# Mixer norm: reciprocal root moved from y to the rows of the output projection, gating of y moved between the taps

## The chip, the cores and the metric

The kernel runs on one core of a Trainium2 chip. The metric is the device time of one execution in microseconds (us), as the median of three runs. The engines are TensorE (PE; PEld are its weight loads), VectorE (DVE), ScalarE (ACT), GpSimd (POOL) and SyncE (SP), which issues the transfers.

## What is computed

Two decoder layers on x of 2 x 256 tokens and 512 features; each of six blocks ends in a residual sum and a layer norm. The change is in one of the blocks only, the mixer of the second layer. Cut to what matters here (H=64 heads of P=64, G=8 groups, I=4096, so a group has 512 features):

```
gate, hbc, dt = split(x @ in_proj_w.T)
xBC = silu(conv_bias + sum_k pad(hbc)[k:k+L] * conv_weight[:, k])      # K=4 taps
state = state * exp(dt*A) + dt*x * B ;  y = state . C + x * D           # per head
yg  = y.reshape(B, L, G, 512)
yn  = (yg * rsqrt(mean(yg*yg, -1) + EPS)).reshape(B, L, I) * norm_weight
out = (yn * silu(gate)) @ out_proj_w.T                                  # I -> 512
x   = layernorm(x + out)
```

The reciprocal root is one number for each token and group. The sum over a group's 512 features of the output projection is linear in it.

## The kernel before

`mixer_groups` does the mixer in eight turns, one for each group g of 512 features. A feature tile is 128 features (partitions) x 512 tokens. There are ten input tiles in a turn: B, C and four x tiles (`NX`=6, with the convolution) and four gate tiles (`CT`=4). Turn 0 is written out; turns 1 to 7 are one hardware loop. All engines follow an order written by hand and meet at semaphores.

**TensorE** in turn g: for each of the six convolution tiles a projection of 12 matmuls of 512 columns (`project_in`; three products for each of four blocks, since each operand is split into a rounded part and a rest), between them the matmuls that spread the cumulated decay over the rows (`broadcast_cum`, L944), and after the first tile `sum_squares(g - 1)`, L950: the sum over the partitions of the squares of the group before. Then three gate tiles, B times C (L1008, L1009), the transposes of x (L1021), the fourth gate tile, `project_out(g - 1)` (48 matmuls), and the products with the decay (L1037) that make y. The conv tiles use PSUM banks 0, 1, 2, 0, 1, 2, and the gate tiles banks 0 to 3, so tile j+3 waits until VectorE has done the three taps of tile j (`tapped`), for j = 0 to 5.

**ScalarE** makes the first tap of each tile (`tap0`, L1091), the exponentials of the decay (L1098), the reciprocal root (`rsqrt`, L1080 and L1082, as exp of -0.5 ln), the rounded part of y (`round_y`, L1086), SiLU, and the squares of y (L1131).

**VectorE** in turn g: three taps of tile 0 (L1183), then `norm_y(g - 1)` (L1169, four multiplications of y by the reciprocal root, which lies the same in every partition, tokens along the free axis), then the taps of tiles 1 to 5, cb and dtx (L1190, L1193), the decay products (L1201) with `add_out(g - 1)` between them (L1146, the projected output is added to x), y itself (L1207), the sum of the squares (L1152), and last `gate_y(g)`: four times y * norm weight * gate (L1158).

**GpSimd** splits weights (L91, L93): the ten input tiles of the next group, when each has been loaded, the rest of y for `project_out` (L1052) after the sixth, and last the output weights of its own group. **SyncE** issues a tile's load when TensorE has used that tile. After turn 7 VectorE does `norm_y` with the rests of y, and TensorE `project_last_out`, which waits first for the split output weights.

```
for j in range(NX):
    ...                                   # three taps of tile j
    if j == 0 and not first:
        norm_y(g - 1)
...
add_squares(g, CT - 1)
gate_y(g)
```

Of the kernel before, what the change touches and what calls it, by code (L numbers as in the profile page):

```python
# [20 lines left out]
ALU = mybir.AluOpType  # L21
ACT = mybir.ActivationFunctionType
AX = mybir.AxisListType

P = 128
B, S, SC, D = 2, 256, 512, 512
T = B * S
TT = T // P
# [12 lines left out]
H1, P1, N1, G1, KC = 64, 64, 128, 8, 4  # L41
HPG = H1 // G1
CT = HPG * P1 // P
# [38 lines left out]
def tensor_and_rest(nc, c, name, shape):  # L82

    at = -(-nc.sbuf_base // 32) * 32
    x = c.enter_context(nc.sbuf_tensor(name, shape, F32))
    return x, nc.alloc_sbuf_tensor_at(f"{name}_rest", shape, F32R, offset=at)
# [778 lines left out]
def mixer_groups(nc, m, ps, s, tables):  # L865
# [12 lines left out]
    with ExitStack() as c:  # L878
        sem = lambda n: c.enter_context(nc.semaphore(f"mx_{n}"))
        sb = lambda n, sh, dt=F32: c.enter_context(nc.sbuf_tensor(f"mx_{n}", sh, dt))  # L880
# [4 lines left out]
        y, y_rest = tensor_and_rest(nc, c, "mx_y", [P, CT, T])  # L885
        ssum = sb("ssum", [P, T])
        ysq, gate, y_hi = sb("ysq", [P, 2, T]), sb("gate", [P, CT, T]), sb("y_hi", [P, CT, T], F32R)
        rlog, rstd = sb("rlog", [P, T]), sb("rstd", [P, T])
        x_ready, gate_ready, bc_ready, exp_done = sem("x_ready"), sem("gate_ready"), sem("bc_ready"), sem("exp_done")
        tap0_done, tapped, xc_ready, gate_done = sem("tap0_done"), sem("tapped"), sem("xc_ready"), sem("gate_done")  # L890
        cb_ready, cb_done, xt_ready, dtx_done = sem("cb_ready"), sem("cb_done"), sem("xt_ready"), sem("dtx_done")
        m_done, y_ready, y_added, sq_done = sem("m_done"), sem("y_ready"), sem("y_added"), sem("sq_done")
        ssq_step, logged, rstd_ready = sem("ssq_step"), sem("logged"), sem("rstd_ready")
        gated, yn_done, out_ready = sem("gated"), sem("yn_done"), sem("out_ready")
        y_cut, y_split, sum_step = sem("y_cut"), sem("y_split"), sem("sum_step")
        block = c.enter_context(nc.Block())

# [27 lines left out]
        def _(pe):  # L925
# [21 lines left out]

            def sum_squares(g):
                pe.wait_ge(sum_step, (g + 1) * (CT - 1))
                pe.matmul(ps[:, 7], m.ones[:], ssum[:], start=True, stop=True).then_inc(ssq_step, 1)  # L950

            def project_last_out(g):

# [122 lines left out]
        @block.scalar  # L1076
        def _(act):
            def rsqrt(g):
                act.wait_ge(ssq_step, g + 1)
                act.activation(rlog[:], ps[:, 7], ACT.Ln, scale=1.0 / (HPG * P1), bias=m.eps[:]).then_inc(logged, 1)  # L1080
                act.wait_ge(logged, g + 1)
                act.activation(rstd[:], rlog[:], ACT.Exp, scale=-0.5).then_inc(rstd_ready, 1)  # L1082

            def round_y(g, k):
                act.wait_ge(yn_done, g * CT + k + 1)
                act.activation(y_hi[:, k], y[:, k], ACT.Copy).then_inc(y_cut, 1)  # L1086

            def turn(g, first):
                def tap0(j):
                    act.wait_ge(x_ready, g * NX + j + 1)  # L1090
                    act.activation(xc[:, j], ps[:, XB[j]], ACT.Identity,  # L1091
                                   bias=s.convb[:, bass.ds(g, 1), j], scale=s.convw[:, bass.ds(g, 1), j, KC - 1]).then_inc(tap0_done, 1)

                def exps(hh):
                    for b in range(B):
                        act.wait_ge(bc_ready, (g * HPG + hh) * B + b + 1)
                        for half, w in enumerate((slice(0, S), slice(S, REACH))):
                            last = act.activation(decay[:, hh, b, w], ps[:, (3, 6)[b], w], ACT.Exp,  # L1098
                                                  bias=s.ncum_tok[:, 2 * b + half, bass.ds(g * HPG + hh, 1)])
                        last.then_inc(exp_done, 1)  # L1100

                if not first:
                    act.wait_ge(y_added, g * CT)
                after, mid = (AFTER_FIRST, MIDWAY_FIRST) if first else (AFTER, MIDWAY)
                hh = 0
                for j in range(NX):
                    for h in range(hh, hh + mid[j]):
                        exps(h)
                    tap0(j)
                    if j == 0 and not first:  # L1110
                        rsqrt(g - 1)
                    for h in range(hh + mid[j], hh + after[j]):
                        exps(h)
                    hh += after[j]
                    if not first and j >= 3:
                        for k in ((0,), (1,), (2, 3))[j - 3]:
                            round_y(g - 1, k)
                act.preload_act_table_set(SILU)
                for j in range(NX):
                    act.wait_ge(tapped, 3 * (g * NX + j + 1))  # L1120
                    act.activation(xc[:, j], xc[:, j], ACT.Silu).then_inc(xc_ready, 1)
                for j in range(CT):
                    act.wait_ge(gate_ready, g * CT + j + 1)
                    if j == 0 and not first:
                        act.wait_ge(yn_done, g * CT)
                    act.activation(gate[:, j], ps[:, GB[j]], ACT.Silu).then_inc(gate_done, 1)
                for k in range(CT):
                    act.wait_ge(y_added, g * CT + k + 1)
                    if k >= 2:
                        act.wait_ge(sum_step, g * (CT - 1) + 1)  # L1130
                    act.activation(ysq[:, k % 2], y[:, k], ACT.Square).then_inc(sq_done, 1)  # L1131
                act.preload_act_table_set(EXP_LN)

            turn(0, True)
            with act.Fori(1, G1) as g:
                turn(g, False)
            rsqrt(G1 - 1)
            for k in range(CT):
                round_y(G1 - 1, k)

        @block.vector
        def _(dve):
            def add_out(g, i, banks=OB):
                dve.wait_ge(out_ready, g * TT + i + 1)
                dve.wait_ge(s.x_summed, g * TT + i + 1)
                dve.tensor_tensor(m.x[:, i], m.x[:, i], ps[:, banks[i]], ALU.add).then_inc(s.x_summed, 1)  # L1146

            def add_squares(g, k):
                dve.wait_ge(sq_done, g * CT + k + 1)
# [1 line left out]
                    dve.wait_ge(sum_step, g * (CT - 1) + k - 1)  # L1151
                dve.tensor_tensor(ssum[:], ysq[:, 0] if k == 1 else ssum[:], ysq[:, k % 2], ALU.add).then_inc(sum_step, 1)  # L1152

            def gate_y(g):

                dve.wait_ge(gate_done, (g + 1) * CT)
                for k in range(CT):
                    dve.scalar_tensor_tensor(out=y[:, k], in0=y[:, k], scalar=s.normw[:, bass.ds(g, 1), k], in1=gate[:, k],  # L1158
                                             op0=ALU.mult, op1=ALU.mult).then_inc(gated, 1)

            def rest_of_y(g, k):
                dve.wait_ge(y_cut, g * CT + k + 1)
                dve.tensor_tensor(y_rest[:, k], y[:, k], y_hi[:, k].bitcast(F32), ALU.subtract).then_inc(y_split, 1)

            def norm_y(g, last_group=False):
                dve.wait_ge(rstd_ready, g + 1)
                for k in range(CT):
                    dve.wait_ge(gated, g * CT + k + 1)
                    dve.tensor_tensor(y[:, k], y[:, k], rstd[:], ALU.mult).then_inc(yn_done, 1)  # L1169
                    if last_group and k > 0:  # L1170
                        rest_of_y(g, k - 1)
                if last_group:
                    rest_of_y(g, CT - 1)

            def turn(g, first):
                for j in range(NX):
                    acc = xc[:, j].rearrange("p (b t) -> p b t", b=B)
                    src = ps[:, XB[j]].rearrange("p (b t) -> p b t", b=B)
                    dve.wait_ge(tap0_done, g * NX + j + 1)
                    for n in range(1, KC):  # L1180
                        if n > 1:
                            dve.wait_ge(tapped, 3 * (g * NX + j) + n - 1)
                        dve.scalar_tensor_tensor(out=acc[:, :, n:], in0=src[:, :, 0:S - n],  # L1183
                                                 scalar=s.convw[:, bass.ds(g, 1), j, KC - 1 - n], in1=acc[:, :, n:],
                                                 op0=ALU.mult, op1=ALU.add).then_inc(tapped, 1)
                    if j == 0 and not first:
                        norm_y(g - 1)
                for b in range(B):
                    dve.wait_ge(cb_ready, g * B + b + 1)
                    dve.tensor_tensor(cb[:, b], ps[:, 4 + b, 0:REACH], s.reach[:], ALU.mult).then_inc(cb_done, 1)  # L1190
# [13 lines left out]
                for k in range(CT):  # L1204
# [3 lines left out]
                                             in1=ps[:, 4 + k % 2], op0=ALU.mult, op1=ALU.add).then_inc(y_added, 1)  # L1208
                    if k >= 2:
                        add_squares(g, k - 1)  # L1210
                add_squares(g, CT - 1)
                gate_y(g)

            dve.sem_inc(s.x_summed, TT)
            turn(0, True)
            with dve.Fori(1, G1) as g:
                turn(g, False)
            norm_y(G1 - 1, True)
            for i in range(TT):
                add_out(G1 - 1, i, range(TT))  # L1220
                dve.wait_ge(s.x_summed, G1 * TT + i + 1)
# [3 lines left out]
def mixer(nc, m, ps, tables, s):  # L1225
    mixer_steps(nc, m, ps, s)
    mixer_groups(nc, m, ps, s, tables)
# [911 lines left out]
```

## Time and profile before

| | |
|---|---|
| median of the runs | 1437.18 us |
| lowest and highest of three runs | 1434.33 and 1439.12 us |
| span of the profiled execution, first to last instruction | 1433.1 us |
| turns 1 to 7 of the mixer, from the first L950 to the last | 317.6 to 735.5 us |
| last output projection and sums | to 762.7 us |
| PE, DVE, ACT, POOL busy over the span | 85%, 66%, 48%, 47% |

The device time of the profiled execution is not listed apart from its span; the runs lie 1.2 to 6.0 us above that span, the median 4.1 us. A share of busy time is a mean over stages with different limits, so the stages of the mixer are read one by one. Idle time in a row stands before the instruction that it is printed with, and the arrow names what ended it.

### The profile page before, as it was taken

What the parts mean: (1) busy time and instruction counts of PE and PEld (TensorE: products, weight loads), DVE (VectorE), ACT (ScalarE), POOL (GpSimd) and SP (SyncE); (2) the same over time, 40 slices, a digit from 0 to 9 for tenths busy, and PEclk for the clock granted to TensorE, in tenths of its full rate; (3) what the DMA queues carried; (4) which work ended last, traced back from release to release, by engine and by line L of the source; (5) the groups of instructions that cost most, each with busy time, mean ns of one, the idle gap of its engine ahead of it and who ended that gap; (6) DMA issues with size and microseconds to landing.
All of it is one profiled execution on the core that took longest, in us unless ns stands there. A gap on an engine that the chain in (4) does not pass through costs nothing. (4 is left out here: it accounts for less than half of the span.)

```text
span 1433.1 us, 20077 instructions
## 1 busy us (share of the span) xinstructions
PE 1212.3 (85%) x5996; PEld 892.8 (62%) x5996; DVE 952.3 (66%) x1628; ACT 692.2 (48%) x1451; POOL 676.5 (47%) x549
## 2 busy tenths in 40 slices
PE   7899777689898988989965989898989898989835
PEld 4444443467575766757644777777777776868624
DVE  2677363676967778687777756666656666665686
ACT  0555100445446354353622757565656565656523
POOL 0000005757657776666335837373736364646050
PEclk9899778899999999999987999999999999999967
DMA  9000000112121212121005102020202010200010
GB/s 356 29 0 0 1 1 1 52 43 67 59 73 51 66 51 66 44 67 65 0 29 191 45 8 67 8 66 7 66 7 66 1 66 7 66 7 29 0 33 30
DMA packets 29473, 67.71 MB, mean 47 GB/s; under 512 B 4800, under 2 KB 6528, under 8 KB 26880
## 3 DMA queue, kind: packets, MB, share of 16 engines
q1 hardware_dynamic: 27856, 64.51, 13.9%
q10 hardware_dynamic: 1584, 2.79, 0.5%
q8 instruction: 17, 0.28, 0.1%
q14 instruction: 16, 0.13, 0.0%
HBM read 66.04 MB, written 1.25 MB: 47 GB/s over the span
## 5 line engine op out<-in xcount | busy, mean ns | idle before, releaser
L76 PE MATMUL ps<-xT_hi,mx_win_hi 128*128 128x512 f32 x320 | 140.1, 438 | 32.2 <-DVE mx_xc L1183 32.2
L1569 ACT ACTIVATE xa_prob<-xa_neg,xa_nmax 128x512 f32<-128x512 f32 x128 | 92.7, 724 | 79.5 <-DVE xa_nmax L1653 77.8
L77 PE MATMUL ps<-xT_rest,mx_win_hi 128*128 128x512 f32 x320 | 129.5, 405 | 0.0
L1183 DVE SCALAR_TENSOR_TENSOR mx_xc<-ps,mx_convw,mx_xc 128x510 f32<-128x510 f32 x144 | 105.8, 744 | 35.6 <-ACT mx_xc L1091 23.0
L78 PE MATMUL ps<-xT_hi,mx_win_rest 128*128 128x512 f32 x320 | 128.9, 403 | 0.0
L91 POOL TENSOR_TENSOR mx_win_hi<-mx_win,zero 128x512 fp32r<-128x512 f32 x80 | 93.6, 1170 | 74.8 <-DMA mx_win<-in_win 55.7
L1653 DVE CUSTOM_DVE_ANT_0 xa_neg<-ps,xa_nmask 128x512 f32<-128x512 f32 x128 | 87.8, 686 | 45.7 <-PE ps L78 44.8
L93 POOL TENSOR_TENSOR mx_win_rest<-mx_win,mx_win_hi 128x512 fp32r<-128x512 f32 x80 | 114.8, 1435 | 6.3
L67 PE MATMUL ps<-ident,xa_prob 128*128 128x128 f32 x512 | 78.1, 275 | 39.3 <-DVE xa_probT_rest L1669 39.3
L91 POOL TENSOR_TENSOR xa_kT_hi<-xa_kT,zero 128x512 fp32r<-128x512 f32 x16 | 16.6, 1040 | 197.0 <-DVE xa_kT L1642 197.0
L1636 DVE TENSOR_TENSOR xa_neg_rest<-xa_neg,xa_sq_hi 128x512 fp32r<-128x512 f32 x48 | 51.2, 1066 | 82.6 <-ACT xa_sq_hi L1554 82.6
L67 PEld LDWEIGHTS ps<-ident,xa_prob 128*128 128x128 f32 x512 | 59.4, 141 | 66.1 <-issue 57.7
L76 PEld LDWEIGHTS ps<-xT_hi,mx_win_hi 128*128 128x128 f32 x320 | 62.5, 195 | 51.5 <-POOL mx_win_rest L93 25.7
L1669 DVE TENSOR_TENSOR xa_probT_rest<-ps,xa_probT_hi 128x512 fp32r<-128x512 f32 x128 | 86.9, 679 | 8.9 <-ACT xa_probT_hi L1579 8.1
L1098 ACT ACTIVATE mx_decay<-ps,mx_ncum_tok 128x256 f32<-128x256 f32 (+1 forms) x256 | 86.3, 428 | 9.9 <-PE ps L944 9.9
L91 POOL TENSOR_TENSOR mx_wout_hi<-mx_wout,zero 128x512 fp32r<-128x512 f32 x32 | 45.7, 1428 | 87.5 <-DMA mx_wout<-in_wout 87.5
L1201 DVE TENSOR_TENSOR mx_decay<-mx_decay,mx_cb 128x768 f32<-128x768 f32 x64 | 79.7, 1288 | 0.0
L1579 ACT ACTIVATE xa_probT_hi<-ps 128x512 fp32r<-128x512 f32 x128 | 74.7, 583 | 4.6 <-PE ps L67 4.3
L1131 ACT ACTIVATE mx_ysq<-mx_y 128x512 f32<-128x512 f32 x32 | 20.2, 632 | 117.2 <-DVE mx_y L1207 105.1
L78 PEld LDWEIGHTS ps<-xT_hi,mx_win_rest 128*128 128x128 f32 x320 | 62.3, 195 | 15.4
L77 PEld LDWEIGHTS ps<-xT_rest,mx_win_hi 128*128 128x128 f32 x320 | 62.8, 196 | 11.5
L1091 ACT ACTIVATE mx_xc<-ps,mx_convb,mx_convw 128x512 f32<-128x512 f32 x48 | 37.3, 779 | 66.4 <-PE ps L78 58.1
(291 smaller groups left out, 3490.3 us busy)
## 6 DMA issues: line engine op xcount, KB each, us to landing
mx_win<-in_win SPq DMA_DIRECT2D x80, 256.0 KB, 2.6
xa_win<-in_xwin SPq DMA_DIRECT2D x48, 256.0 KB, 2.6
mx_wout<-in_wout SPq DMA_DIRECT2D x8, 1024.0 KB, 4.8
xa_wout<-in_xwout SPq DMA_DIRECT2D x8, 1024.0 KB, 4.7
ctx<-in_ctx SPq DMA_DIRECT2D x1, 2048.0 KB, 13.7
xa_ctxT<-in_ctxT SPq DMA_DIRECT2D x2, 1024.0 KB, 7.0
wqkv<-in_wqkv ACTq DMA_DIRECT2D x4, 384.0 KB, 7.2
xT<-in_xT SPq DMA_DIRECT2D x4, 256.0 KB, 7.3
```

Of the source, the lines that this page charges most:

```text
L67: last = pe.transpose(psum_bank[:, k * P:(k + 1) * P], src[:, k * P:(k + 1) * P], ident)
L76: pe.matmul(out, a_hi, b_hi, start=start and n == 0, stop=False)
L77: pe.matmul(out, a_hi, b_lo, start=False, stop=False)
L78: last = pe.matmul(out, a_lo, b_hi, start=False, stop=stop and n == len(terms) - 1)
L91: pool.tensor_tensor(hi, x, m.zero[:].to_broadcast([P, x.shape[-1]]), ALU.add).then_inc(cut, 1)
L93: pool.tensor_tensor(rest, x, hi.bitcast(F32), ALU.subtract).then_inc(done, 1)
L1098: last = act.activation(decay[:, hh, b, w], ps[:, (3, 6)[b], w], ACT.Exp, bias=s.ncum_tok[:, 2 * b + half, bass.ds(g * HPG + hh, 1)])
L1183: dve.scalar_tensor_tensor(out=acc[:, :, n:], in0=src[:, :, 0:S - n], scalar=s.convw[:, bass.ds(g, 1), j, KC - 1 - n], in1=acc[:, :, n:], ...
L1201: dve.tensor_tensor(decay[:, hh], decay[:, hh], cb[:], ALU.mult).then_inc(m_done, 1)
L1569: act.activation(prob[:, sl], neg[:, u % 2], ACT.Exp, scale=-1.0, bias=nmax[:, sl:sl + 1], accum_out=den[:, sl:sl + 1]).then_inc(exped, 1)
L1653: dve.tensor_tensor_reduce(neg[:, u % 2], ps[:, u % 2], s.nmask[:, qb], 1.0, 3.0e38, ALU.add, ALU.min, nmax[:, sl:sl + 1]).then_inc(masked, 1)
L1669: dve.tensor_tensor(probT_rest[:, w % 2, :, t0:t0 + P], ps[:, 2 + u % 2].rearrange("p (k t) -> p k t", k=NB), probT_hi[:, w % 2, :, t0:t0 ...
```

## The change

The reciprocal root is no longer multiplied into y. `sum_squares` now puts the sums with tokens in the partitions: four small matmuls, each with a 128x128 block of ssum as the stationary operand and one column of ones as the moving one. `rsqrt` works on 128x4 instead of 128x512, and `add_out` multiplies each row of the projected output by its token's reciprocal root while it adds it to x. `norm_y` is gone; `round_y` waits for the gating instead. `gate_y` no longer stands at the end of a turn: its four multiplications for group g-1 are dealt out in turn g, one behind the taps of each of the tiles 0 to 3. After turn 7 the four gatings are followed by the rests of y.

```diff
-        rlog, rstd = sb("rlog", [P, T]), sb("rstd", [P, T])
+        rlog, rstd = sb("rlog", [P, TT]), sb("rstd", [P, TT])
...
             def sum_squares(g):
                 pe.wait_ge(sum_step, (g + 1) * (CT - 1))
-                pe.matmul(ps[:, 7], m.ones[:], ssum[:], start=True, stop=True).then_inc(ssq_step, 1)
+                for i in range(TT):
+                    last = pe.matmul(ps[:, 7, i:i + 1], ssum[:, i * P:(i + 1) * P], m.ones[:, 0:1], start=True, stop=True)
+                last.then_inc(ssq_step, 1)
...
-                act.activation(rlog[:], ps[:, 7], ACT.Ln, scale=1.0 / (HPG * P1), bias=m.eps[:]).then_inc(logged, 1)
+                act.activation(rlog[:], ps[:, 7, 0:TT], ACT.Ln, scale=1.0 / (HPG * P1), bias=m.eps[:]).then_inc(logged, 1)
...
             def round_y(g, k):
-                act.wait_ge(yn_done, g * CT + k + 1)
+                act.wait_ge(gated, g * CT + k + 1)
...
                     if j == 0 and not first:
-                        act.wait_ge(yn_done, g * CT)
+                        act.wait_ge(gated, g * CT)
...
             def add_out(g, i, banks=OB):
...
-                dve.tensor_tensor(m.x[:, i], m.x[:, i], ps[:, banks[i]], ALU.add).then_inc(s.x_summed, 1)
+                dve.wait_ge(rstd_ready, g + 1)
+                dve.scalar_tensor_tensor(out=m.x[:, i], in0=ps[:, banks[i]], scalar=rstd[:, i:i + 1], in1=m.x[:, i],
+                                         op0=ALU.mult, op1=ALU.add).then_inc(s.x_summed, 1)
...
-            def gate_y(g):
-
-                dve.wait_ge(gate_done, (g + 1) * CT)
-                for k in range(CT):
-                    dve.scalar_tensor_tensor(out=y[:, k], in0=y[:, k], scalar=s.normw[:, bass.ds(g, 1), k], in1=gate[:, k],
-                                             op0=ALU.mult, op1=ALU.mult).then_inc(gated, 1)
+            def gate_y(g, k):
+                dve.wait_ge(gate_done, g * CT + k + 1)
+                dve.scalar_tensor_tensor(out=y[:, k], in0=y[:, k], scalar=s.normw[:, bass.ds(g, 1), k], in1=gate[:, k],
+                                         op0=ALU.mult, op1=ALU.mult).then_inc(gated, 1)
...
-            def norm_y(g, last_group=False):
-                dve.wait_ge(rstd_ready, g + 1)
-                for k in range(CT):
-                    dve.wait_ge(gated, g * CT + k + 1)
-                    dve.tensor_tensor(y[:, k], y[:, k], rstd[:], ALU.mult).then_inc(yn_done, 1)
...
-                    if j == 0 and not first:
-                        norm_y(g - 1)
+                    if j < CT and not first:
+                        gate_y(g - 1, j)
...
                 add_squares(g, CT - 1)
-                gate_y(g)
...
-            norm_y(G1 - 1, True)
+            for k in range(CT):
+                gate_y(G1 - 1, k)
+                if k > 0:
+                    rest_of_y(G1 - 1, k - 1)
+            rest_of_y(G1 - 1, CT - 1)
```

## Rows read from the trace of the kernel before

**Rows 1.** The profile's page: span, and busy time by engine.

```profile
span 1433.1 us, 20077 instructions
PE 1212.3 (85%) x5996; PEld 892.8 (62%) x5996; DVE 952.3 (66%) x1628; ACT 692.2 (48%) x1451; POOL 676.5 (47%) x549
```

**Rows 2.** Windows of turns 1, 2, 7: length; busy PE, PEld, DVE, ACT, POOL; PEclk; DMA.

```profile
317.60:371.60 54.00, 52.49 (x276) 39.46 (x274) 40.45 (x51) 28.80 (x61) 33.92 (x27) 1.00 0.22 69
371.60:433.20 61.60, 54.37 (x275) 40.65 (x275) 47.95 (x52) 28.64 (x61) 43.30 (x33) 0.97 0.19 60
...
679.30:735.50 56.20, 49.86 (x262) 37.27 (x262) 40.84 (x52) 28.33 (x60) 17.10 (x13) 1.00 0.05 19
```

**Rows 3.** Waits in turns 2 to 7: total us, times, longest.

```profile
PE ps L76 <- DVE mx_xc L1183: 32.2, 12, 4.9
```

**Rows 4.** Timeline of PE in turn 2: start, us, what, idle before.

```profile
371.55 1.12 PE L950 MATMUL ps<-mx_ssum,ones 128*128 128x512 f32 x2 [0.47 <-DVE mx_ssum L1152]
...
380.36 0.49 PE L76 MATMUL ps<-xT_hi,mx_win_hi 128*128 128x512 f32 x1 [1.12 <-DVE mx_xc L1183]
...
388.96 0.69 PE L76 MATMUL ps<-xT_hi,mx_win_hi 128*128 128x512 f32 x1 [4.89 <-DVE mx_xc L1183]
```

**Rows 5.** Timeline of DVE in turn 2.

```profile
371.42 6.38 DVE L1158 SCALAR_TENSOR_TENSOR mx_y<-mx_y,mx_normw,mx_gate 128x512 f32<-128x512 f32 x4
...
380.15 6.25 DVE L1169 TENSOR_TENSOR mx_y<-mx_y,mx_rstd 128x512 f32<-128x512 f32 x4
386.32 7.39 DVE L1183 SCALAR_TENSOR_TENSOR mx_xc<-ps,mx_convw,mx_xc 128x510 f32<-128x510 f32 x9
```

**Rows 6.** Window just behind the long wait of turn 2, columns as in rows 2.

```profile
388.90:392.30 3.40, 3.34 (x8) 2.70 (x9) 2.97 (x5) 0.00 (x0) 2.02 (x2) 0.53 0.00 0
```

**Rows 7.** Timeline of PE at the head of turn 7.

```profile
679.25 1.12 PE L950 MATMUL ps<-mx_ssum,ones 128*128 128x512 f32 x2 [0.47 <-DVE mx_ssum L1152]
688.06 0.50 PE L76 MATMUL ps<-xT_hi,mx_win_hi 128*128 128x512 f32 x1 [1.10 <-DVE mx_xc L1183]
692.90 0.49 PE L76 MATMUL ps<-xT_hi,mx_win_hi 128*128 128x512 f32 x1 [1.13 <-DVE mx_xc L1183]
```

**Rows 8.** Timeline of PE in turn 1.

```profile
317.58 1.02 PE L950 MATMUL ps<-mx_ssum,ones 128*128 128x512 f32 x2
318.44 0.49 PE L944 MATMUL ps<-mx_cum_rows,mx_sel 128*128 x2
...
328.86 0.53 PE L76 MATMUL ps<-xT_hi,mx_win_hi 128*128 128x512 f32 x1
...
331.99 0.53 PE L76 MATMUL ps<-xT_hi,mx_win_hi 128*128 128x512 f32 x1
...
336.15 0.49 PE L76 MATMUL ps<-xT_hi,mx_win_hi 128*128 128x512 f32 x1
...
344.67 0.60 PE L1008 MATMUL ps<-mx_xc 128*128 128x256 f32 x2
...
345.98 1.04 PE L1021 MATMUL ps<-ident,mx_xc 128*128 128x128 f32 x8
```

**Rows 9.** Timeline of ACT in turn 1: the first taps of tiles 1 and 5.

```profile
321.89 0.78 ACT L1091 ACTIVATE mx_xc<-ps,mx_convb,mx_convw 128x512 f32<-128x512 f32 x1 [0.66 <-PE ps L78]
...
336.08 0.78 ACT L1091 ACTIVATE mx_xc<-ps,mx_convb,mx_convw 128x512 f32<-128x512 f32 x1 [0.17 <-PE ps L78]
```

**Rows 10.** Instructions on y and x: durations in ns, minimum, median, maximum.

```profile
L1158 DVE SCALAR_TENSOR_TENSOR mx_y<-mx_y,mx_normw,mx_gate x32: 746/1524/1781, 316.8 to 740.0; 128x512 f32<-128x512 f32 x32
L1207 DVE SCALAR_TENSOR_TENSOR mx_y<-mx_xc,mx_dskip,ps x32: 735/747/751, 309.4 to 732.3; 128x512 f32<-128x512 f32 x32
L1052 POOL TENSOR_TENSOR mx_y_rest<-mx_y,mx_y_hi x28: 1265/1293/1304, 341.1 to 704.0; 128x512 fp32r<-128x512 f32 x28
```

**Rows 11.** Lines of DVE in turn 1: count, busy us, mean ns.

```profile
L1146 DVE TENSOR_TENSOR x<-x,ps 128x512 f32<-128x512 f32 x4 | 2.7, 679 | 2.0 <-PE ps L78 2.0
```

**Rows 12.** After turn 7, all engines.

```profile
742.68 1.59 POOL L93 TENSOR_TENSOR mx_wout_rest<-mx_wout,mx_wout_hi 128x512 fp32r<-128x512 f32 x1
...
745.57 0.76 PE L76 MATMUL ps<-mx_wout_hi,mx_y_hi 128*128 128x512 f32 x1 [8.91 <-DVE mx_y_rest L1163]
...
757.36 0.69 DVE L1146 TENSOR_TENSOR x<-x,ps 128x512 f32<-128x512 f32 x1 [8.73 <-PE ps L78]
```

More of the change, by code:

```diff
@@ L893, in mixer_groups @@
         ssq_step, logged, rstd_ready = sem("ssq_step"), sem("logged"), sem("rstd_ready")
-        gated, yn_done, out_ready = sem("gated"), sem("yn_done"), sem("out_ready")
+        gated, out_ready = sem("gated"), sem("out_ready")
         y_cut, y_split, sum_step = sem("y_cut"), sem("y_split"), sem("sum_step")
@@ L1163, in rest_of_y @@
                 dve.tensor_tensor(y_rest[:, k], y[:, k], y_hi[:, k].bitcast(F32), ALU.subtract).then_inc(y_split, 1)
-            def norm_y(g, last_group=False):
-                dve.wait_ge(rstd_ready, g + 1)
-                for k in range(CT):
-                    dve.wait_ge(gated, g * CT + k + 1)
-                    dve.tensor_tensor(y[:, k], y[:, k], rstd[:], ALU.mult).then_inc(yn_done, 1)
[L1170 to L1173, printed above, removed]
             def turn(g, first):
```

## The prediction

> **What bounds the kernel now.** I read four views. First the page, for the span and the engines' shares [rows 1]: PE is the fullest, but the mean says little of one stage. Then windows, one for each turn of the mixer, cut where L950 starts, since the change touches nothing else. Turn 1 takes 54.0 us and turns 2 to 6 take 61.5 or 61.6 each with the same work (turn 2 stands for the five); turn 7, in which POOL has no tiles left to split, takes 56.2 [rows 2]. The reader is to see that a turn of the same kernel can already be done in 54.0 us. Third the waits [rows 3]: in turns 2 to 7 PE stands 32.2 us in twelve waits, all for the taps of VectorE. The timeline shows where: in turn 2 1.12 us before tile 3, which needs the taps of tile 0, and 4.89 us before tile 4, which needs those of tile 1 [rows 4]. VectorE is late there because the four gatings (6.38 us) stand ahead of the taps of tile 0, and the four multiplications of norm_y (6.25 us) ahead of those of tile 1 [rows 5]. The long wait has a second price: behind it the granted clock is 0.53, the lower level of 1.2 GHz, against 1.00 in turn 1 [rows 2, 6]. Between 6.0 us of waits and a turn's 7.6 us of excess (61.6 - 54.0) lie 1.6 us, which I put down to this clock: 3.4 us at 0.53 instead of 1.00 do 1.6 us less work.
>
> So the mixer is bound by PE wherever VectorE lets it run, and by the chain of taps at each turn's head.
>
> **Turns 2 to 6: can VectorE now keep ahead of PE?** Take the start of L950 as zero of a turn. PE's dates in the unhindered turn 1 [rows 8]: tile 4 starts at 328.86 - 317.58 = 11.3, tile 5 at 14.4, gate tile 0 at 18.6; gate tiles 1 and 2 follow at a third each of the stretch to 344.67, so at 21.4 and 24.3. They need the taps of tiles 1, 2, 3, 4 and 5. VectorE is free at -0.1, when the gatings start now (371.42 against 371.55) [rows 4, 5]. One tile's taps take 7.39 / 3 = 2.5 us, one gating between POOL's splits 6.38 / 4 = 1.6 us [rows 5]. I let the taps of tile 0 start at 0.6, after ScalarE's first tap: done 3.1. Gating: 4.7. The first tap of tile 1 is ready at 321.89 + 0.78 - 317.58 = 5.1 [rows 8, 9]; so taps of tile 1 to 7.6, gating 9.2, tile 2 to 11.7, gating 13.3, tile 3 to 15.8, gating 17.4, tile 4 to 19.9, tile 5 (first tap ready at 19.3 [rows 8, 9]) to 22.4. Against PE's dates that leaves 3.7, 2.7, 2.8, 1.5 and 1.9 us. No wait is left, hence no gap before which the clock could fall, and the turn becomes a turn 1.
>
> Gain: five turns from 371.55 to 679.25 are 307.7 us [rows 4, 7]; five of 371.55 - 317.58 = 53.97 [rows 4, 8] are 269.9. That is 37.8 us. Turn 7 gives back its two waits, 1.10 + 1.13 = 2.2 us; its clock is 1.00 already [rows 2, 7]. Turn 1 has nothing to give. Together 40.0.
>
> What this relies on: round_y waits for the gating now. The gated tiles are there at 4.7, 9.2, 13.3 and 17.4, and ScalarE rounds them between the exponentials of tiles 3, 4 and 5, the last pair behind the first tap of tile 5 (19.3), so it is not held. POOL is busy 43.3 us in turn 2 [rows 2], under 54, and its loads are issued by SP when PE has used a tile, so they come earlier with PE. The rest of y, which project_out needs, takes POOL 4 x 1.29 us [rows 10] as before. The SP queue is not reordered.
>
> **The small matmuls.** Each of the four has a 128x128 fp32 stationary block and one moving column. fp32 takes two passes (L950 has two records for one matmul [rows 8]), so eight loads and eight matmuls stand where two long ones stood; those took 318.44 - 317.58 = 0.86 us until the next matmul. The trace has no matmul of one column. Nearest rows: eight with short moving operands in L1008 and L1009 take 345.98 - 344.67 = 1.31, eight transposes about 1.04 [rows 8]. I take 1.2, so +0.3 a turn, on PE's path in the seven turns: 2.1 us. Below: the loads alone at the transposes' pace of 0.13 are 1.04 and one column costs nothing more; I allow 0, since eight loads do not go under the two matmuls of now. Above: load and matmul strictly one after the other; the transposes' eight in that case cost three times 1.04, some 3.2 us, so +2.3 a turn, 16.4 in all.
>
> The trace shows loads of full 128 columns in a stream at least every 0.16 us, by the eight of L1008 and L1009. The Trainium skill ("TensorE: Matmul & The Clock Gate", section "LDWEIGHTS (loading the stationary operand)") gives a load as its columns divided by 1.2, in ns, an estimate of 107 ns here whatever the number of rows. By it eight loads are 0.86 us and the sum would be 2.1 us lower than mine.
>
> **add_out** becomes an instruction with a scalar of its own and a PSUM operand: as L1207, 747 ns, instead of 679 [rows 10, 11]. Four in a turn are +0.3 us. They stand between the decay products, under the 48 matmuls of project_out on PE, and in the turns cost nothing; uncovered it would be 2 us in seven turns. Its wait for the root is met tens of us before. ScalarE's logarithm and exponential shrink from 128x512 to 128x4 and are not on PE's path.
>
> **After turn 7.** PE stands 8.91 us before the last projection and starts at 745.57 [rows 12]. Now it needs y gated, rounded, and its rest, without norm_y: gating 0 from the turn's end, 735.5 [rows 2], to 737.1, rounding 738, rest 0 by about 740. But project_last_out waits first for the output weights, which POOL has split at 742.68 + 1.59 = 744.27 [rows 12]. So the wait goes over from DVE to POOL, and only 745.57 - 744.27 = 1.3 us come back. Behind it VectorE adds and takes statistics four times in a chain from 757.36 [rows 12]; there add_out's +0.07 counts, 0.3 in all. Net 1.0.
>
> **Sum.** 40.0 + 1.0 - 2.1 = 38.9 us off the profiled execution's span: 1433.1 - 38.9 = 1394.2. The median is 4.1 us above that span [rows 1], so I expect 1398.3.
>
> **The rivals.**
>
> (A) *VectorE stays a little late.* A gating has two SBUF operands; its time is 0.746 us alone and 1.524 in the median, beside POOL's splits [rows 10]. If each waited for a whole instruction of POOL, 0.75 + 1.29 = 2.04, the chain is 1.8 us later at tile 4: 0.3 us past PE's date, 2 us in all. If more goes wrong and each full turn keeps two waits like turn 7's, 2.2 us, six turns give 13.4 back: 1411.7. For it: the chain's slack is only 1.5 us. Against: POOL does four of its contended instructions fewer per turn than now.
> The rows agree with a rule of the Trainium skill ("SBUF — State Buffer", section "Who interferes with whom"): a VectorE instruction with two SBUF inputs and a GpSimd one that reads SBUF exclude each other, and the second waits for the whole of the first. By it a gating can cost up to the 2.04 us above, and the sum would be 2 us less good.
>
> (B) *The small matmuls run one after the other*, at the upper bound above: 1398.3 + 14.3 = 1412.6. For it: nothing in their neighbourhood covers them, PE comes straight from a wait for ssum. Against: all short matmuls of the trace overlap with loads.
>
> (C) *Slower than before.* One mechanism: gatings between the taps hold the taps up more than gatings before them. It would take the 7.6 us of gain and the 1.5 us of slack in a turn, over four gatings: each 1.6 + 9.1 / 4 = 3.9 us. From there on the kernel is slower; at 4.2 us each, five turns lose 1.3 us each, 1444. The longest of 32 is 1.78 [rows 10].
>
> (D) *No change*: another engine sets 61.5 us. Turn 7, the same work on four engines without POOL's tile splits, takes 56.2 with two waits of DVE in it, and POOL is busy 43 of 61.6 [rows 2]. If POOL were the pace of turns 2 to 6, PE would wait for it there; the waits name VectorE alone.
>
> **Numbers.** Forecast 0.72; (A) 0.11; (B) 0.10; (C) 0.03; (D) 0.04. Low end: no cost for the small matmuls (-2.1) and the lowest run instead of the median (-2.9), and a little for turns shorter than turn 1: 1392. High end: to (A) and nearly (B), 1412. A measurement tells apart about 0.3%, 4.3 us. Faster 0.93, within it 0.03, slower 0.04.
>
> **What would show it.** Right: turns 2 to 6 are about 54.3 us from L950 to L950 at a granted clock of 1.00, no wait of L76 for L1183; DVE shows taps in threes with one gating of 1.5 to 1.6 us between; L950 has eight short records within 1.2 us; PE's last wait ends with POOL's L93 at about 705; add_out 0.75 us. Wrong: waits of PE for the taps of tile 4 or 5 with a clock of half behind them (A); over 2 us from L950 to the next L944 (B); PE waiting at project_out for POOL's rest of y.

## The result, and the profile after

The changed kernel takes 1395.28 us (median of four runs, 1394.33 to 1396.16), the kernel before 1437.28 us (four runs): ratio 0.9701, 95% interval 0.9684 to 0.9719, 42 us less. The forecast was 1398.3. The profiled execution has a span of 1394.3 us and a device time of 1396.16.

First the windows of turns 1, 2 and 7, the answer to [rows 2]. Columns as there.

```profile
316.90:370.90 54.00, 52.52 (x282) 40.00 (x280) 40.28 (x47) 27.95 (x62) 34.45 (x27) 1.00 0.23 69
370.90:424.90 54.00, 52.51 (x280) 40.03 (x280) 40.33 (x47) 27.79 (x61) 41.77 (x33) 1.00 0.21 68
...
641.00:695.00 54.00, 49.55 (x269) 37.92 (x269) 35.84 (x48) 27.53 (x60) 16.13 (x13) 1.00 0.05 19
```

All seven turns are 54.0 or 54.1 us at a granted clock of 1.00. Next the waits of PE from turn 1 to the first matmul of the last projection, as in [rows 3] (two of the rows; the others are 4.0 us or less in total).

```profile
PE ps L76 <- POOL mx_wout_rest L93: 7.4, 1, 7.4
...
PE ps L951 <- DVE mx_ssum L1156: 6.2, 7, 3.4
```

No row for the taps is left: the 32.2 us of [rows 3] are gone. The 6.2 us for ssum were there before too: 0.47 at the head of each of turns 2 to 7 [rows 4] and 3.40 behind turn 7. Now PE in turn 2, for [rows 4, 8]: the sum of squares, tile 4, tile 5, gate tile 0.

```profile
370.93 1.05 PE L951 MATMUL ps<-ones,mx_ssum 128*128 128x1 f32 x8 [0.47 <-DVE mx_ssum L1156]
371.85 0.48 PE L944 MATMUL ps<-mx_cum_rows,mx_sel 128*128 x2
...
382.26 0.53 PE L76 MATMUL ps<-xT_hi,mx_win_hi 128*128 128x512 f32 x1
...
385.39 0.53 PE L76 MATMUL ps<-xT_hi,mx_win_hi 128*128 128x512 f32 x1
...
389.55 0.49 PE L76 MATMUL ps<-xT_hi,mx_win_hi 128*128 128x512 f32 x1
```

They lie 11.3, 14.5 and 18.6 us behind L951, PE's dates of turn 1 in [rows 8]. And VectorE in the same turn, for [rows 5]: taps (L1175) in threes, one gating (L1160) between.

```profile
378.68 1.18 DVE L1160 SCALAR_TENSOR_TENSOR mx_y<-mx_y,mx_normw,mx_gate 128x512 f32<-128x512 f32 x1
379.77 2.52 DVE L1175 SCALAR_TENSOR_TENSOR mx_xc<-ps,mx_convw,mx_xc 128x510 f32<-128x510 f32 x3
382.21 1.68 DVE L1160 SCALAR_TENSOR_TENSOR mx_y<-mx_y,mx_normw,mx_gate 128x512 f32<-128x512 f32 x1
383.82 2.52 DVE L1175 SCALAR_TENSOR_TENSOR mx_xc<-ps,mx_convw,mx_xc 128x510 f32<-128x510 f32 x3
386.25 1.46 DVE L1160 SCALAR_TENSOR_TENSOR mx_y<-mx_y,mx_normw,mx_gate 128x512 f32<-128x512 f32 x1
387.63 2.52 DVE L1175 SCALAR_TENSOR_TENSOR mx_xc<-ps,mx_convw,mx_xc 128x510 f32<-128x510 f32 x3
390.42 2.53 DVE L1175 SCALAR_TENSOR_TENSOR mx_xc<-ps,mx_convw,mx_xc 128x510 f32<-128x510 f32 x3 [0.27 <-ACT mx_xc L1093]
```

The taps of tiles 2 to 5 are done 11.4, 15.4, 19.2 and 22.0 us behind L951; the forecast chain had 11.7, 15.8, 19.9 and 22.4. Last, the end of the mixer, for [rows 12], from the timelines of POOL, PE and DVE.

```profile
702.12 1.59 POOL L93 TENSOR_TENSOR mx_wout_rest<-mx_wout,mx_wout_hi 128x512 fp32r<-128x512 f32 x1
```

```profile
694.97 1.36 PE L951 MATMUL ps<-ones,mx_ssum 128*128 128x1 f32 x8 [3.40 <-DVE mx_ssum L1156]
703.76 0.80 PE L76 MATMUL ps<-mx_wout_hi,mx_y_hi 128*128 128x512 f32 x1 [7.43 <-POOL mx_wout_rest L93]
```

```profile
715.65 0.75 DVE L1149 SCALAR_TENSOR_TENSOR x<-ps,mx_rstd,x 128x512 f32<-128x512 f32 x1 [10.01 <-PE ps L78]
```

PE's last wait has changed hands, from DVE's rest of y to POOL's split weights, and is 7.43 us instead of 8.91.

### The profile page after: what moved, and what is told of

It is laid out like the page before. It is cut to its first block and busy times, and to the rows that moved or that the text cites. A ratio compares the mean times of both kernels' runs of the same rounds, so it can differ in the third digit from the quotient of the medians.

```text
span 1394.3 us, 20133 instructions
## 1 busy us (share of the span) xinstructions
PE 1204.4 (86%) x6044; PEld 893.3 (64%) x6044; DVE 906.9 (65%) x1596; ACT 685.5 (49%) x1451; POOL 668.1 (48%) x549
## 3 DMA queue, kind: packets, MB, share of 16 engines
HBM read 66.04 MB, written 1.25 MB: 48 GB/s over the span
## 5 line engine op out<-in xcount | busy, mean ns | idle before, releaser
L76 PE MATMUL ps<-xT_hi,mx_win_hi 128*128 128x512 f32 x320 | 136.6, 427 | 0.0
L1175 DVE SCALAR_TENSOR_TENSOR mx_xc<-ps,mx_convw,mx_xc 128x510 f32<-128x510 f32 x144 | 107.2, 745 | 40.6 <-ACT mx_xc L1093 27.8
L77 PE MATMUL ps<-xT_rest,mx_win_hi 128*128 128x512 f32 x320 | 126.6, 396 | 0.0
L91 POOL TENSOR_TENSOR mx_wout_hi<-mx_wout,zero 128x512 fp32r<-128x512 f32 x32 | 40.4, 1262 | 87.9 <-DMA mx_wout<-in_wout 87.9
L76 PEld LDWEIGHTS ps<-xT_hi,mx_win_hi 128*128 128x128 f32 x320 | 60.6, 190 | 15.4 <-issue 1.4
L78 PEld LDWEIGHTS ps<-xT_hi,mx_win_rest 128*128 128x128 f32 x320 | 60.4, 189 | 14.5
L91 POOL TENSOR_TENSOR xa_win_hi<-xa_win,zero 128x512 fp32r<-128x512 f32 x48 | 55.7, 1161 | 21.9 <-DMA xa_win<-in_xwin 21.6
```

Of the source, the lines that this page charges most:

```text
L76: pe.matmul(out, a_hi, b_hi, start=start and n == 0, stop=False)
L77: pe.matmul(out, a_hi, b_lo, start=False, stop=False)
L78: last = pe.matmul(out, a_lo, b_hi, start=False, stop=stop and n == len(terms) - 1)
L91: pool.tensor_tensor(hi, x, m.zero[:].to_broadcast([P, x.shape[-1]]), ALU.add).then_inc(cut, 1)
```

## The experiments

Eight kernels in two sets. Each was timed beside the kernel before on the same chip, which took 1437.8 us in the first set and 1437.7 in the second, against the 1437.3 beside the changed kernel. A difference from the changed kernel therefore goes across sets, and tenths of a microsecond in it mean little.

**1. The dealing alone.** The kernel before, with gating and root multiplied into y in pairs behind the taps.

```diff
-                    if j == 0 and not first:
-                        norm_y(g - 1)
+                    if j < CT and not first:
+                        gate_y(g - 1, j)
+                        norm_y(g - 1, j)
...
                 add_squares(g, CT - 1)
-                gate_y(g)
```

> The kernel before with only the dealing: the four gatings and also the four multiplications by the reciprocal root stand in pairs behind the taps of tiles 0 to 3; the root stays in y. My theory (what counts is the date of each tile's taps): with 1.5 us for a gating and for a multiplication the chain from L950 is 3.1 (tile 0), 8.6, 14.1, 19.6, 25.1, 27.6 us against PE's dates 7.3, 11.3, 14.4, 18.6, 21.4, 24.3: PE waits 1.0 us before gate tile 0 and 1.7 us more before gate tile 1 and little after, about 3 to 4 us a turn in turns 2 to 6, none in turn 7; turns of 57.5 us, kernel about 1415 us (up to 1422 if the clock falls behind a wait). Rival 1, only VectorE's total work counts: no gain, 1437. Rival 2, only the order counts: as the changed kernel, 1395.

Measured 1418.44 us, ratio 0.9865 (0.9844 to 0.9887), 19.4 us under the kernel before. PE waits about 0.34 us before gate tile 0 and 2.45 to 2.48 before gate tile 1 in turns 2 to 6, where 1.0 and 1.7 were expected, and not at all for taps in turn 7 (54.0 us). Turn 1, where no wait was expected, has one of 1.45 us for the taps and takes 55.7. The turns show more than was asked. Windows of turns 4 and 5:

```profile
490.10:548.90 58.80, 54.46 (x274) 40.62 (x274) 44.94 (x51) 28.89 (x61) 42.14 (x33) 0.97 0.21 62
548.90:606.10 57.20, 52.91 (x274) 39.45 (x274) 45.34 (x51) 28.72 (x61) 41.99 (x33) 1.00 0.20 64
```

and the waits in them, from the timeline of PE:

```profile
514.78 0.74 PE L76 MATMUL ps<-xT_hi,mx_win_hi 128*128 128x512 f32 x1 [2.45 <-DVE mx_xc L1176]
...
573.55 0.50 PE L76 MATMUL ps<-xT_hi,mx_win_hi 128*128 128x512 f32 x1 [2.48 <-DVE mx_xc L1176]
```

Same work, same wait, but 1.6 us between the turns: behind one wait the clock fell (0.97 over the turn, the first matmul 0.74 us long), behind the other it did not. It fell in turns 2, 3, 4 and 6 (58.7 or 58.8 us each) and stayed in turn 5. So the new place of the gatings and of the multiplications, with none of them taken away, gives 19.4 of the 42 us by itself, and both rivals fall (no gain; all of it).

**2. The removal alone.** The changed kernel with the four gatings back at the end of a turn.

```diff
-                    if j < CT and not first:
-                        gate_y(g - 1, j)
...
                 add_squares(g, CT - 1)
+                for k in range(CT):
+                    gate_y(g, k)
```

> The changed kernel with its four gatings put back to the end of a turn, so that only the removal of the four multiplications is left. My theory: taps of tile 0 done 8.8 us after L951 against PE's date of 7.3, so the wait of about 1.1 us before tile 3 comes back in turns 2 to 7, and the long one of 4.9 us does not (tile 1's taps at 11.3 against 12.4); granted clock 1.00; turns of 55.2 us, kernel about 1402 us. Rival, the dealing carries half of the gain or more: 1415 us or above, with a second wait before tile 4.

Measured 1400.08 us, ratio 0.9729 (0.9709 to 0.975), where 1402 was expected. One wait of the two is back, in each of turns 2 to 7, with nothing behind it at the lower clock (turn 2 and its wait):

```profile
371.60:426.60 55.00, 52.64 (x280) 40.02 (x280) 41.30 (x48) 27.86 (x61) 41.86 (x33) 1.00 0.21 67
```

```profile
380.43 0.49 PE L76 MATMUL ps<-xT_hi,mx_win_hi 128*128 128x512 f32 x1 [1.15 <-DVE mx_xc L1175]
```

The removal alone gives 38 us, the dealing 19 alone, both together 42. They are not additive, since either takes most of the same wait away: once PE is not kept waiting, less work on VectorE brings nothing more.

**3. The price of the clock.** In the kernel before, PE's long idle time is filled with matmuls whose result is not used.

```diff
+                    if j == 4 and not first:
+                        pe.wait_ge(logged, g)
+                        for n in range(18):
+                            pe.matmul(ps[:, 7], m.xT_hi[:, 0, 0:P], m.xT_hi[:, 0], start=True, stop=True)
                     if j >= 3:
                         pe.wait_ge(tapped, 3 * (g * NX + j - 2))
```

> The kernel before with 18 matmuls of 512 columns that nobody uses put in front of PE's wait for the taps of tile 1 (4.2 us of work into bank 7), where PE stands 4.9 us in turns 2 to 6. My theory, that 1.6 us of each such turn is the lower clock behind that wait: turns 2 to 6 shrink from 61.5 to 59.9 us at a granted clock of 1.00, although PE does 4.2 us more; turn 1, which has no wait, grows from 54.0 to 58.2, turn 7 from 56.2 to 59.3; together 1436.5 us. Rival, the clock has no part in it and the 1.6 us are something else: turns 2 to 6 stay at 61.5 and the kernel takes 1444.5.

Measured 1436.43 us, ratio 0.9998 (0.9984 to 1.0012). Turn 3, and the stretch behind what is left of the wait (0.82 us), to be held against [rows 6]:

```profile
435.90:496.10 60.20, 57.01 (x293) 42.80 (x293) 47.90 (x52) 28.70 (x61) 43.45 (x33) 1.00 0.19 61
```

```profile
393.20:396.60 3.40, 3.33 (x15) 2.55 (x16) 2.97 (x5) 0.11 (x1) 2.04 (x2) 1.00 0.00 0
```

PE does 4.2 us more in such a turn, and it takes 60.1 us, 1.5 less than the 61.6 of [rows 2]: 15 matmuls are counted in the 3.4 us where there were 8. Turns 1 and 7 grew to 58.1 and 59.0 us and took the gain back. From the start of tile 4 to the end of the turn there were 44.2 us in turn 2 of the kernel before; with the fillers there are 42.7, as in turn 1 before (328.86 to 371.55 [rows 4, 8]). So of the excess of 7.6 us in a turn 6.0 are waits and 1.5 the clock, where the prediction had 1.6; 0.1 is left open.

**4. The small matmuls twice.**

```diff
-                for i in range(TT):
+                for i in 2 * list(range(TT)):
```

> The changed kernel with the four one-column matmuls of the sum of squares issued twice in each group. From the trace of the changed kernel one set takes 0.92 us from its start to the next matmul, as much as the long form did. If the array's occupation by the eight loads is what it costs, each of turns 1 to 7 grows by 0.8 to 0.95 us: turns of 54.9 us, kernel 1401.5. Rival, most of the 0.92 is a latency paid once, and a set more costs under 0.4 us: 1398 or less.

Measured 1403.52 us, ratio 0.9759 (0.9739 to 0.978), 8.2 us over the changed kernel, more than either theory. In the profiled execution the seven turns are 10.1 us longer. Turns 2 and 3:

```profile
371.70:428.20 56.50, 54.96 (x289) 41.97 (x289) 40.02 (x47) 27.88 (x61) 40.99 (x33) 0.97 0.21 65
428.20:483.10 54.90, 53.39 (x289) 40.93 (x289) 40.29 (x47) 27.81 (x61) 41.71 (x33) 1.00 0.20 67
```

An undisturbed turn is 54.9, so a further set costs 0.9 us, the theory put first. But in turn 2, and again in turn 5, the clock was at its lower level for a while behind the sixteen records of L951 (eight matmuls of two passes), and such a turn is 1.6 us longer. In turn 2 it fell three matmuls of 512 columns behind them:

```profile
375.20:382.00 6.80, 6.80 (x26) 4.90 (x25) 2.62 (x5) 2.74 (x8) 6.64 (x6) 0.78 0.14 39
```

That is 3.2 us of the 10.1; a longer wait for ssum at the head of turn 5 (1.32 us) is another 0.85. Why the clock fell in two turns of seven stays open.

**5. The wait for the last weights by quarters,** in the changed kernel.

```diff
-                pe.wait_ge(s.wout_split, (g + 1) * CT)
                 pe.wait_ge(s.x_summed, (g + 1) * TT)
                 pe.wait_ge(gate_done, (g + 1) * CT)
                 for k in range(CT):
+                    pe.wait_ge(s.wout_split, g * CT + k + 1)
```

> The changed kernel with one wait moved: the last output projection waits for each quarter of the split output weights when it comes to it, instead of for all four at its start. If POOL's last split is what holds PE at 703.8 us in the changed kernel, PE starts behind the first rest of y, at 699.5 us, and is 4.2 us earlier; its first twelve matmuls still run at the lower clock and take 5 us, so that the second quarter is ready: kernel 1391 us. Rival: PE starves between the quarters, the start moves but the end by 2 us or less: 1393.5 or above.

Measured 1390.14 us, ratio 0.9677 (0.9655 to 0.9699). The wait of 7.43 us is 3.02:

```profile
695.83 1.86 PE L951 MATMUL ps<-ones,mx_ssum 128*128 128x1 f32 x8 [4.22 <-DVE mx_ssum L1156]
700.71 0.77 PE L76 MATMUL ps<-mx_wout_hi,mx_y_hi 128*128 128x512 f32 x1 [3.02 <-DVE mx_y_rest L1165]
```

From L951 to the first matmul there are 4.88 us instead of 8.79, 3.9 less. But PE starts at 700.71, where 699.5 was expected, and only 3.1 us before the 703.76 of the changed kernel: the other 0.8 were lost ahead of L951, which waited 4.22 us for ssum instead of 3.40. The edit is reached only behind that wait. In this execution the first addition of the squares (L1156) took 1.52 us instead of 0.69, beside a split of POOL that had started 0.07 us before it (691.06 and 691.13); in the changed kernel the addition was the first of the two (691.08 and 691.09). What is left of the 5.1 us between the medians is not the edit's: in the profiled executions the stages behind the last projection differ too, by 2.8 us. POOL was the end of PE's wait in the changed kernel, as the prediction had it.

**6. The sum of the squares behind tile 1,** on PE and ScalarE.

```diff
-                    if j == 0 and not first:
+                    if j == 1 and not first:
                         sum_squares(g - 1)
```

> The changed kernel with the sum of the squares (PE) and the reciprocal root (ScalarE) behind tile 1 instead of tile 0. PE's wait of 0.47 us for ssum at the head of each of turns 1 to 7 is gone; if a turn is set by PE alone, turns take 53.5 instead of 54.0 us and the kernel 1392 us. Rival: VectorE's chain, with 1.5 us of slack at tile 4, or the exponentials then set the turn, and less than half of it comes: 1394 or above.

Measured 1389.17 us, ratio 0.9667 (0.9648 to 0.9685): 6.1 us less than the changed kernel, where 3.3 were expected. Two starts of L951, turns 2 and 3:

```profile
373.28 0.95 PE L951 MATMUL ps<-ones,mx_ssum 128*128 128x1 f32 x8
...
426.54 0.95 PE L951 MATMUL ps<-ones,mx_ssum 128*128 128x1 f32 x8
```

A turn is 53.3 us, 0.7 less. More goes than the wait of 0.47: in the changed kernel L951 starts in turn 2 0.86 us behind the matmul before it (370.07), where PE's pace is 0.23, and then takes 0.92 us instead of the 0.81 of turn 1, which has no wait. That is 0.63 + 0.11 = 0.74 us, and only six turns, 2 to 7, begin with the wait: 4.4 us, where 7 x 0.47 = 3.3 were expected. The rest of the 6.1 is not the edit's, as far as the trace shows: another 0.9 us is a shorter stretch at the lower clock at the start of the last projection, 8 matmuls instead of 12. VectorE's slack was enough: no wait of PE for the taps came.

**7 and 8. Both edits; and both with twelve unused matmuls** behind the last sum of squares, into a bank that is free.

```diff
             sum_squares(G1 - 1)
+            for n in range(12):
+                pe.matmul(ps[:, 6], m.xT_hi[:, 0, 0:P], m.xT_hi[:, 0], start=True, stop=True)
             project_last_out(G1 - 1)
```

> The two edits just named together in the changed kernel. They lie at different places of PE's path, so the gains add: 4.2 + 3.3 us off, 1388 us. Rival: they share something, and the kernel stays at the better of the two, 1391.

> As the one before, with 12 matmuls of 512 columns that nobody uses on PE behind the last sum of squares, where PE stands idle for over 3 us. If idleness is why the first twelve matmuls of the last output projection run at the lower clock (0.43 us apart instead of 0.23), they now take 2.8 us instead of 5.1: 2.3 us less, 1385.7 us, as long as y and the weights are there; the second quarter then may wait about 1 us, 1386.7. Rival: the clock falls all the same, or the fillers delay y's matmuls: 1388 or above.

Measured 1387.34 us, ratio 0.9645 (0.9627 to 0.9664), and 1386.10, ratio 0.9638 (0.9616 to 0.966). Both edits together are 7.9 us under the changed kernel, where 7.5 were expected and the two had measured 5.1 and 6.1 alone; the runs of the one kernel with both spread over 6.4 us (1384.88 to 1391.28), so medians do not say whether the gains add. The traces can: from the head of turn 1 to the first matmul of the last projection there are 386.8 us in the changed kernel, 383.7 in experiment 5, 382.3 in 6 and 379.5 in 7, so 3.1 and 4.4 alone and 7.3 together.

The intervals of 7 and 8 overlap, so the runs do not show what the fillers bring. The traces do, with one execution each. The first twelve matmuls of the last projection in the changed kernel take 5.1 us at half the clock (a window of it):

```profile
703.70:708.90 5.20, 5.14 (x12) 4.12 (x13) 1.85 (x3) 0.63 (x1) 0.01 (x1) 0.50 0.00 0
```

In the kernel with the fillers, PE and then VectorE (the first rest of y, and the first addition to x):

```profile
694.65 4.59 PE L1049 MATMUL ps<-xT_hi 128*128 128x512 f32 x12
699.08 0.39 PE L76 MATMUL ps<-mx_wout_hi,mx_y_hi 128*128 128x512 f32 x1
```

```profile
696.74 1.52 DVE L1167 TENSOR_TENSOR mx_y_rest<-mx_y,mx_y_hi 128x512 fp32r<-128x512 f32 x1
708.40 0.75 DVE L1151 SCALAR_TENSOR_TENSOR x<-ps,mx_rstd,x 128x512 f32<-128x512 f32 x1 [3.90 <-PE ps L78]
```

The fillers take most of the slow stretch upon themselves (4.4 us for twelve), and the projection's matmuls stand 0.23 us apart from its first on, where it was 0.43 for the first twelve. They end late: the first rest of y is there at 698.26, and PE starts on it 0.8 us later. Even so VectorE's first addition comes 14.7 us behind L951 (693.74), against 17.1 in the kernel of experiment 7 (693.20 to 710.28). The kernel with the fillers has the lowest median of all, 51.6 us under the kernel before.

## Why the prediction held, and where it missed

**The bound of the mixer** was named rightly. From the first L950 to the last there were 735.53 - 317.58 = 417.95 us before; now L951 starts at 317.01 and at 694.97, 377.96 us. The gain is 40.0 us, the forecast's 40.0 for turns 2 to 7, before its deduction. Experiment 3 shows the split of a turn's excess into waits and clock, experiments 1 and 2 that the date of each tile's taps decides: which of the two waits stays came as worked out in 2, while in 1 the waits came at the tiles expected but at other sizes, and one in turn 1 was not foreseen.

**The chain of taps** was forecast up to 0.7 us too late, because the gatings were taken at 1.6 us each; in turn 2 the first took 0.74 us and the three shown above 1.18 to 1.68, and the median of all is 1.404. The slack at tile 4 that the forecast gave as 1.5 us was 2.3: its taps are done at 19.2 and gate tile 1 starts at 21.5. So (A) did not come about; the longest of the 32 gatings is 1.76 us, under its 2.04. Nothing came near the 3.9 us a gating that (C) needed. POOL, 41.8 us busy in a turn of 54, set nothing (D).

**The small matmuls** are the term that was mis-sized: 2.1 us were put down for them, and the cost is none. L951 takes 0.81 us in turn 1 until the next L944, the long form took 0.86 [rows 8]; in turn 2, behind a wait, it is 0.92 (371.85 - 370.93) against 0.96. (B) falls with it. I had taken 1.2 us, between eight transposes (1.04) and the eight of L1008 and L1009 (1.31, a mean of 0.16 each). Rows that lie between those of [rows 8] keep the two lines apart:

```profile
345.11 0.38 PE L1009 MATMUL ps<-mx_xc 128*128 128x128 f32 x2
345.33 0.60 PE L1008 MATMUL ps<-mx_xc 128*128 128x256 f32 x2
```

The two L1008 with 256 moving columns take 345.11 - 344.67 = 0.44 us, 0.22 each, and the two L1009 with 128 only 0.22, 0.11 each. One column goes at the pace of these, 0.115 us each (0.92 / 8), and experiment 4 gives 0.9 for a further set of eight. So the eight are not held up by their moving column; that it is the load that sets 0.11, I conclude and no run shows apart. The figure of the Trainium skill ("TensorE: Matmul & The Clock Gate", section "LDWEIGHTS (loading the stationary operand)"), an estimate of 0.107 us a load, was the better one, and by it the forecast would have been 1396.2. The trace agrees with it within 0.01 us a load.

**The end of the mixer** came nearly as worked out: PE's start is 1.25 us earlier beyond the turns' gain (1.3 forecast), held by POOL. From VectorE's first addition to the first transposes of x there are 9.50 us instead of 9.24, since the four additions take 741 ns in the median instead of 676, and the projection took 0.1 more. So 0.9 of the net 1.0 came.

**From span to median** the forecast added 4.1 us, and here lie the 3.0 us between 1398.3 and the measured 1395.28: the median after is only 1.0 above the span of its profiled execution. That execution has 1396.16 - 1394.3 = 1.9 us around its span, and those of the eight experiments 1.7 to 1.8. By the same 1.8 us, an estimate, the profiled execution of the kernel before took about 1434.9 us, near the lowest of its runs (1434.33), so 2.3 of the 4.1 us were its distance from the median.

**The span** itself came out as forecast, 1394.3 for 1394.2, and that closeness is luck. The stages behind the mixer, the same code in both, took 2.3 us more in the profiled execution after, 2.0 of it in PE's busy time:

```profile
736.97:1394.30 657.33, 572.62 (x2728) 454.17 (x2728) 425.76 (x862) 378.25 (x736) 321.37 (x269) 0.96 0.10 35
```

```profile
778.03:1433.10 655.07, 570.57 (x2728) 452.34 (x2728) 425.86 (x862) 378.15 (x736) 321.65 (x269) 0.96 0.11 36
```

(the kernel after, then before, both from PE's first wait for the context tiles). These 2.3 us are scatter of executions: the same stretch was 655.5 us in experiments 2, 4, 5 and 8, 654.7 in 1 and 656.9 in 6. Another 0.4 went between the first transposes of x and that wait (11.82 us instead of 11.43), again in the same code. So errors cancelled: 2.1 us too little gain in the small matmuls and 0.6 of turn 0 not foreseen on one side, 0.1 less than forecast at the mixer's end, and 0.4 and 2.3 lost behind it, on the other.

## What to carry to other kernels

Look at the date at which each tile of a slow engine's chain is needed, not at that engine's busy share: in this kernel moving work behind the date (19 us) and removing it (38 us) bought largely the same wait, and together 42. Where the same loop has one turn without the wait, that turn's length is a good forecast for all of them: here it held to 0.1 us. When a wait goes, look for the next one on the same instruction; here POOL's ended only 1.3 us before DVE's, and one moved semaphore wait took 3.9 us off it. Where a group of rows gives a mean pace, look whether its rows are alike: 0.16 us was the mean of 0.22 and 0.11.

## What the runs showed of the hardware

The granted clock does not follow a wait's length alone. PE's waits of 1.10 to 1.18 us (the kernel before in turn 7, experiment 2) and one of 1.45 (experiment 1, turn 1) had a clock of 1.00 behind them; those of 2.45 to 2.48 in experiment 1 were followed by the lower level in four turns of five, at 1.6 us each; those of 4.89 in the kernel before in five of five. In experiment 4 it fell too, behind sixteen one-column records and a wait of only 0.47 us in turn 2, and not in turn 3. Where PE idles before a dense stretch, unused matmuls can take the slow part upon themselves; in experiment 8 they paid even though they ended 0.8 us after the real work was ready.

Which of two instructions of VectorE and GpSimd starts first can be worth 0.8 us. An addition with both inputs in SBUF took 1.52 us beside a split that had started 0.07 us before it, and 0.69 when it was itself ahead by 0.01 us (experiment 5 and the changed kernel). The same stands in experiment 7 (1.51 us, started 0.08 behind) and in turn 5 of experiment 4 (1.57 us, 0.02 behind), and each time L951 waited for ssum some 0.8 us longer.
